# A cross-feature tower on one core: the squares' float32 matmul in three float32r passes, the rows' products on GpSimd

## The chip, the cores and the metric

The kernel runs on 1 core of a Trainium2 chip. The metric is the device time of one launch in microseconds, taken as the median of several runs; 940.34 us for the kernel before. Its engines are TensorE (matmuls, PE in the profile; PEld is its weight load), VectorE (DVE), ScalarE (ACT), GpSimd (POOL) and SyncE (SP, which issues DMAs).

## The reference

512 rows are looked up in 32 tables, 32 numbers each. Two layers of feature crossing follow, each summed over the 32 dimensions at the end, then a small MLP. Cut to what matters:

```python
e = jnp.stack([tbl_0[ids[:, 0]], ..., tbl_31[ids[:, 31]]], axis=1)      # (512, 32, 32)
prev, outs = e, []
for W in (filter_0, filter_1):                                           # (1, 1024, 128), (1, 4096, 128)
    z = jnp.einsum('bhd,bmd->bhmd', e, prev).reshape(b, -1, d)
    prev = jax.nn.relu(jnp.einsum('bpd,pn->bnd', z, W[0]))
    outs.append(prev)
z = jnp.sum(jnp.concatenate(outs, axis=1), axis=-1)                      # (512, 256)
h = jnp.maximum(jnp.concatenate([z, dense_ctx], axis=1) @ W_top1 + b_top1, 0.0)
y = jnp.maximum(h @ W_top2 + b_top2, 0.0) @ W_top3
```

## The kernel before

**Groups and steps.** The batch is 4 tiles of 128 rows, the 32 dimensions 8 groups of 4: 32 groups, `n` or `g`, of 512 columns (4 dimensions x 128 rows). Each group has 16 steps `s`. A step does two PSUM banks of the second layer, of three matmuls each: high part of the maps times high part of the filter (L251), high times low (L252), low times high (L255), all in float32r. ScalarE takes the first bank of a step (4 scaled copies into `prod`, L430; GpSimd adds those up), VectorE the second (4 multiply-adds into `acc`, L608 and L611). Both sorts of bank are rings of three: TensorE fills a bank when the engine behind it has freed the one three steps earlier.

**The first layer of the next group** runs between these banks, by tables of steps (`SUMS_AT`, `L1_AT`, `TURN_AT`, ...). It uses that a product of two fields comes from the square of their sum. At steps 0, 3, 6 and 9 a matmul with a 0/1 matrix sums the pairs of fields (`pair_sums`, L234) into the bank `ps_u`; ScalarE squares the bank (`square`, L408) into `squares`; at steps 4, 7, 10 and 13 TensorE multiplies the squares with the filter (`pairs_layer1`, L244) in plain float32. At step 13 ScalarE and VectorE take the relu's high and low parts (`high_part` L412, `low_part` L544), and TensorE waits for the low part at the last matmul of the next group's first bank.

**The rows two groups ahead** are staged in `xn`: ScalarE writes the embedding's high part (`x_high_part`, L391, step 1), VectorE the products of the fields (`make_tail`, L528, step 1) and the low parts (`x_low_part` L533, step 2; `tail_low_part` L538, step 5). At step 12 TensorE transposes them (`turn`, L226) into `ps_u`, which the pair sums have left by then, and ScalarE copies them out (`evacuate`, L401).

**GpSimd**, in its order: in each quarter `c` of a group the gathers due (`gather`, L179; groups 0 to 20), then, once ScalarE's four steps are there, a pair addition of 1024 elements (L190) and a sum of 512 (L193); after the four quarters the `fold` of 1024 (L200). **VectorE** finishes the group before at steps 7, 8 and 10 (`finish`: L563 adds GpSimd's fold into `acc`, L567 adds the halves, L575 adds the relu into the sum over dimensions); in groups 9, 17 and 25 it also folds a finished tile for the MLP (`fold_tile`).

Each engine works through its instructions in the order of the program, and waits on semaphores; the waits in these functions are all there are. Group 0's first layer is done before the loop, and the MLP at the end.

Of the kernel before, what the change touches and what calls it, by code (L numbers as in the profile page):

```python
# [39 lines left out]
X_HIGH_AT, T_HIGH_AT, HIGH_AT = 1, 4, 13  # L40
TAIL_MADE_AT, X_LOW_AT, T_LOW_AT, LOW_AT, S1_AT = 1, 2, 5, 13, 15
FINISH_AT = {7: 0, 8: 1, 10: 2}
FOLD_AT = {4: 0, 11: 1, 12: 2, 14: 3}
FIRST_GATHERS = 12
# [22 lines left out]
def cin_tower(nc, dense, ids, tables, w_top1, b_top1, w_top2, b_top2, w_top3, w0_a, w0_b, w1, out):  # L67
# [3 lines left out]
    with ExitStack() as ctx:  # L71
# [11 lines left out]
        squares = sb("squares", [P, KQ, D_GROUP * P])  # L83
# [3 lines left out]
        w0q = w0m_b  # L87
        w0t = sb("w0t", [P, MAPS])
# [49 lines left out]
        x_high, tail_made, tail_high, staged = map(sem, ("x_high", "tail_made", "tail_high", "staged"))  # L138
        turned, evacuated, summed, squared, l1_steps = map(sem, ("turned", "evacuated", "summed", "squared", "l1_steps"))
# [36 lines left out]
        def _(pool):  # L176
# [25 lines left out]

            nc.gpsimd.memset(ident[:, :], 0.0).then_inc(ident_steps, 1)
# [8 lines left out]
            for g in range(GROUPS):  # L212
                for c in range(D_GROUP):
                    for t, f in gathers_at(g, c):
                        gather(t, f)
                    add_products(g, c)
                fold(g)

        @block.tensor
        def _(pe):  # L220
            def turn(n):
                pe.wait_ge(staged, 2 * (n + 1))
                if n >= 1:
                    pe.wait_ge(squared, KQ * n)
# [4 lines left out]
            def pair_sums(n, kq):  # L229
                if kq == 0:  # L230
                    pe.wait_ge(evacuated, n + 1)
                elif n >= 1:
                    pe.wait_ge(squared, KQ * n + kq)
# [8 lines left out]
            def pairs_layer1(n, kq):  # L242
                pe.wait_ge(squared, KQ * n + kq + 1)
                nc.tensor.matmul(ps_c1[:, :], w0q[:, kq, :], squares[:, kq, :], start=False,  # L244
                                 stop=kq == KQ - 1).then_inc(l1_steps, 1)
# [89 lines left out]
            pe.wait_ge(w0_ready, 2)  # L335
# [25 lines left out]
        def _(act):  # L361
# [31 lines left out]
            def tail_high_part(n):  # L393
                act.wait_ge(tail_made, n + 1)
# [80 lines left out]
        def _(dve):  # L475
# [10 lines left out]
            for k in range(1, SHIFTS):  # L486
# [21 lines left out]
                                    op=ALU.subtract).then_inc(w0_ready, 1)  # L508
# [164 lines left out]
```

## Time and profile before

| what | value |
|---|---|
| median of 3 runs | 940.34 us (940.28 to 940.38) |
| the profiled execution | 940.1 us, its span 938.3 us |
| TensorE busy | 897.4 us (96%), weight loads 684.6 us (73%) |
| VectorE busy | 788.7 us (84%) |
| GpSimd busy | 710.8 us (76%) |
| ScalarE busy | 706.0 us (75%) |

The profile is of one execution; busy time is that in which an engine runs at least one instruction. A matmul's record is longer than the time until the next can start, so of TensorE the starts tell more than the durations. In the rows `out<-in` are the tiles that an instruction writes and reads, `x4` says that so many are merged, and what stands in brackets is idle time before it and who ended it.

### The profile page before, as it was taken

Reading aid. Unit: us, or ns where it says so; the run is one execution under the profiler, and the core shown is the slowest. Engines: PE = TensorE matmul, PEld = TensorE weight load, DVE = VectorE, ACT = ScalarE, POOL = GpSimd, SP = SyncE. Lnnn points to the kernel's source line nnn. Section 1 sums busy time; section 2 is a strip of 40 time slices with the busy share of each in tenths; the row PEclk is TensorE's granted clock in tenths of the full one; section 3 lists DMA queues with packets and bytes.
Section 4 is the critical chain, followed back from the end, with each engine's and each line's share of the span. In section 5 each row is a group of like instructions: output and inputs, shape, how many; then the busy total and the mean of one; then the engine's idle time right before and its main releaser. Section 6 shows DMA issues by size and latency. Waiting matters only on the chain.

```text
span 938.3 us, 13568 instructions
## 1 busy us (share of the span) xinstructions
PE 897.4 (96%) x3740; PEld 684.6 (73%) x3740; DVE 788.7 (84%) x2358; ACT 706.0 (75%) x2332; POOL 710.8 (76%) x422
## 2 busy tenths in 40 slices
PE   1299999999999999999999999999999999999999
PEld 0267777777777777777777777777777777777775
DVE  4058899898899998988998998889888998988891
ACT  3178787778788778787787787887877787887772
POOL 6777888888888888888888888877667676766672
PEclk9999999999999999999999999999999999999999
DMA  6000000000000000000000000000000000000000
GB/s 174 13 11 3 4 3 4 3 3 3 4 4 3 3 4 3 4 3 4 4 3 4 3 4 4 4 2 1 2 1 1 0 1 1 1 0 1 1 1 0
DMA packets 9332, 6.82 MB, mean 7 GB/s; under 512 B 4279, under 2 KB 7959, under 8 KB 9256
## 3 DMA queue, kind: packets, MB, share of 16 engines
q0 software_dynamic: 4096, 2.11, 1.5%
q1 hardware_dynamic: 4002, 3.28, 1.3%
q8 instruction: 29, 0.48, 0.2%
q10 hardware_dynamic: 1158, 0.57, 0.2%
q14 instruction: 47, 0.39, 0.1%
HBM read 5.95 MB, written 0.00 MB: 6 GB/s over the span
## 4 chain that ended last, share of the span: by engine, by line
PE 94%; POOL 3%; DVE 1%; issue 1%; DMA 1%; ACT 0%
PE bank L251 25%; PE bank L252 25%; PE bank L255 25%; PE bank L244 12%; PE bank L234 3%; POOL sb_emb L179 3%; PE bank L226 1%; PE bank L240 1%; PE bank L309 1%; PE bank L341 1%; DVE sb_acc L611 1%; PE bank L299 1%; PE bank L298 1%; PE bank L300 0%; DMA sb_ids<-ids 0%
## 5 line engine op out<-in xcount | busy, mean ns | idle before, releaser
L430 ACT ACTIVATE sb_prod<-bank,sb_emb 128x128 f32<-128x128 f32 x2048 | 584.6, 369 | 175.8 <-PE bank L255 173.2
L611 DVE SCALAR_TENSOR_TENSOR sb_acc<-bank,sb_emb,sb_acc 128x128 f32<-128x128 f32 x1792 | 502.4, 339 | 73.6 <-PE bank L255 73.6
L251 PE MATMUL bank<-sb_w_hi,sb_c_hi 128*128 128x512 f32 x1024 | 452.9, 442 | 1.3 <-DVE sb_acc L611 0.9
L190 POOL TENSOR_TENSOR sb_gpair<-sb_prod 128x1024 f32<-128x1024 f32 x128 | 312.7, 2443 | 167.7 <-ACT sb_prod L430 165.8
L255 PE MATMUL bank<-sb_w_hi,sb_c_lo 128*128 128x512 f32 x1024 | 401.5, 392 | 0.0
L252 PE MATMUL bank<-sb_w_lo,sb_c_hi 128*128 128x512 f32 x1024 | 401.1, 392 | 0.0
L251 PEld LDWEIGHTS bank<-sb_w_hi,sb_c_hi 128*128 128x128 f32 x1024 | 192.6, 188 | 68.5 <-DVE sb_acc L608 13.7
L252 PEld LDWEIGHTS bank<-sb_w_lo,sb_c_hi 128*128 128x128 f32 x1024 | 192.7, 188 | 66.8 <-issue 29.8
L255 PEld LDWEIGHTS bank<-sb_w_hi,sb_c_lo 128*128 128x128 f32 x1024 | 192.1, 188 | 42.7 <-DVE sb_c_lo L544 0.4
L193 POOL TENSOR_TENSOR sb_gsum<-sb_gpair 128x512 f32<-128x512 f32 x128 | 192.8, 1506 | 10.0
L179 POOL DMA_INDIRECT sb_emb<-tbl,sb_ids x128 | 127.6, 997 | 28.4 <-issue 17.2
L244 PE MATMUL bank<-sb_squares,sb_w0m_b 128*128 128x512 f32 x256 | 130.1, 591 | 0.0
L608 DVE TENSOR_SCALAR sb_acc<-bank,sb_emb 128x128 f32<-128x128 f32 x256 | 76.7, 339 | 14.8 <-PE bank L255 14.7
L200 POOL TENSOR_TENSOR sb_gfold<-sb_gsum 128x1024 f32<-128x1024 f32 x32 | 77.0, 2407 | 2.5
L408 ACT ACTIVATE sb_squares<-bank 128x512 f32<-128x512 f32 x128 | 78.3, 614 | 0.6 <-PE bank L234 0.6
L563 DVE TENSOR_TENSOR sb_acc<-sb_acc,sb_gfold 128x1024 f32<-128x1024 f32 x32 | 68.5, 2139 | 4.8 <-POOL sb_gfold L200 4.8
L244 PEld LDWEIGHTS bank<-sb_squares,sb_w0m_b 128*128 128x128 f32 x256 | 48.2, 188 | 11.5 <-issue 0.9
L234 PE MATMUL bank<-sb_xt,sb_pick 112*128 112x512 f32 x128 | 50.2, 396 | 0.7 <-ACT sb_xt L401 0.7
L533 DVE TENSOR_TENSOR sb_xn<-sb_emb,sb_xn 128x128 fp32r<-128x128 f32 x32 | 45.8, 1431 | 3.3 <-ACT sb_xn L391 3.3
L528 DVE TENSOR_TENSOR sb_tail_raw<-sb_emb 128x64 f32<-128x64 f32 x32 | 14.7, 459 | 22.9 <-DMA sb_emb<-tbl,sb_ids 22.9
L391 ACT ACTIVATE sb_xn<-sb_emb 128x128 fp32r<-128x128 f32 x32 | 14.8, 461 | 20.0 <-DMA sb_emb<-tbl,sb_ids 20.0
L234 PEld LDWEIGHTS bank<-sb_xt,sb_pick 112*128 112x128 f32 x128 | 24.0, 188 | 5.7 <-ACT sb_xt L401 0.8
(68 smaller groups left out, 304.4 us busy)
## 6 DMA issues: line engine op xcount, KB each, us to landing
sb_emb<-tbl,sb_ids POOLq DMA_INDIRECT x128, 2.4
sb_wt<-W_top SPq DMA_DIRECT2D x2, 512.0 KB
sb_w0m<-w_a ACTq DMA_DIRECT2D x1, 256.0 KB
sb_w0m_b<-w_b ACTq DMA_DIRECT2D x1, 256.0 KB
sb_ids<-ids SPq DMA_DIRECT2D x1, 64.0 KB, 3.1
sb_wt_d<-W_top SPq DMA_DIRECT2D x1, 32.0 KB
sb_dense<-dense_ctx SPq DMA_DIRECT2D x1, 32.0 KB
sb_w0t<-w_a ACTq DMA_DIRECT2D x1, 24.0 KB
```

The lines of the kernel that those rows point to most:

```text
L179: nc.gpsimd.indirect_dma_start(out=emb[:, t, f, :], out_offset=None, in_=tables[f], in_offset=bass.IndirectOffsetOnAxis(ap=ids_sb[:, t, f: ...
L190: nc.gpsimd.tensor_tensor(out=gpair[:, :], in0=both[:, 0:2 * BANK], in1=both[:, 2 * BANK:4 * BANK], op=ALU.add).then_inc(sums, 1)
L193: nc.gpsimd.tensor_tensor(out=gsum[:, c, :], in0=gpair[:, 0:BANK], in1=gpair[:, BANK:2 * BANK], op=ALU.add).then_inc(sums, 1)
L200: nc.gpsimd.tensor_tensor(out=gfold[:, :, :], in0=gsum[:, :, 0:BANK // 2], in1=gsum[:, :, BANK // 2:BANK], op=ALU.add).then_inc(folded, 1)
L234: nc.tensor.matmul(sums_bank(n, kq)[:, :], pick[0:ROWS, kq, :], xt[0:ROWS, n % 2, :], start=True, stop=True).then_inc(summed, 1)
L244: nc.tensor.matmul(ps_c1[:, :], w0q[:, kq, :], squares[:, kq, :], start=False, stop=kq == KQ - 1).then_inc(l1_steps, 1)
L251: nc.tensor.matmul(bank[:, :], hi, w1_hi[:, cols], start=True, stop=False)
L252: nc.tensor.matmul(bank[:, :], hi, w1_lo[:, cols], start=False, stop=False)
L255: nc.tensor.matmul(bank[:, :], lo, w1_hi[:, cols], start=False, stop=True).then_inc(full, 1)
L408: nc.scalar.activation(squares[:, kq, :], bank[:, :], ACT.Square).then_inc(squared, 1)
L430: last_product = nc.scalar.activation(prod[:, k % PROD_RING, cols], bank[:, cols], ACT.Copy, scale=emb[:, t, h, d0 + c:d0 + c + 1])
L611: ins = nc.vector.scalar_tensor_tensor(out=half, in0=source, scalar=x_h, in1=half, op0=ALU.mult, op1=ALU.add)
```

## The change

The first layer's float32 matmul of the squares is replaced by three float32r matmuls: high filter x high squares, low filter x high squares, high filter x low squares. For them the filter is split once, at the start, into `w0q_hi` and `w0q_lo`; the product of the two low parts is left out. The squares are split as they arise: ScalarE squares the bank in place, waits for that, and copies it to `z_hi` (float32r); VectorE subtracts `z_hi` from the bank into `z_lo`, a ring of two (`low_square`, after its own work of the same step, 0, 3, 6 or 9). What waited for `squared` before it wrote over the bank (`pair_sums`, `turn`) now waits for `low_squared`.

The staging of the rows two groups ahead, all but its ScalarE part, moves from VectorE to GpSimd: `make_tail` and `x_low_part` in the first quarter of a group and `tail_low_part` in the second, each behind the gathers and ahead of the quarter's additions. ScalarE's high part moves from step 1 to step 0. The first two groups' rows stay on VectorE, with semaphores of their own (`tail_first`, `staged_first`).

```diff
@@ -37,10 +37,11 @@
 SUMS_AT = {0: 0, 3: 1, 6: 2, 9: 3}
 L1_AT = {4: 0, 7: 1, 10: 2, 13: 3}
 TURN_AT = 12
-X_HIGH_AT, T_HIGH_AT, HIGH_AT = 1, 4, 13
-TAIL_MADE_AT, X_LOW_AT, T_LOW_AT, LOW_AT, S1_AT = 1, 2, 5, 13, 15
+X_HIGH_AT, T_HIGH_AT, HIGH_AT = 0, 4, 13
+LOW_AT, S1_AT = 13, 15
 FINISH_AT = {7: 0, 8: 1, 10: 2}
 FOLD_AT = {4: 0, 11: 1, 12: 2, 14: 3}
+Z_LO_RING = 2
...
-        squares = sb("squares", [P, KQ, D_GROUP * P])
+        z_hi = sb("z_hi", [P, KQ, D_GROUP * P], f32r)
+        z_lo = sb("z_lo", [P, Z_LO_RING, D_GROUP * P], f32r)
...
+        w0q_hi = sb("w0q_hi", [P, KQ, MAPS], f32r)
+        w0q_lo = sb("w0q_lo", [P, KQ, MAPS], f32r)
...
+            def make_tail(n):
+                if n % GROUPS_TILE == 0:
+                    pool.wait_ge(gathered[n // GROUPS_TILE], 16 * FIELDS)
+                if n >= 4:
+                    pool.wait_ge(staged, 2 * (n - 3))
+                else:
+                    pool.wait_ge(staged_first, 2 * (n - 1))
+                rows = x_rows(n)
+                nc.gpsimd.tensor_tensor(out=tail_raw[:, n % 2, :, :], in0=rows[:, :, 0:TAIL], in1=rows[:, :, TAIL:2 * TAIL],
+                                        op=ALU.mult).then_inc(tail_made, 1)
+
+            def x_low_part(n):
+                pool.wait_ge(x_high, n + 1)
+                nc.gpsimd.tensor_tensor(out=xn[:, n % 2, :, X_LO], in0=x_rows(n), in1=xn[:, n % 2, :, X_HI].bitcast(f32),
+                                        op=ALU.subtract).then_inc(staged, 1)
+
+            def tail_low_part(n):
+                pool.wait_ge(tail_high, n + 1)
+                nc.gpsimd.tensor_tensor(out=xn[:, n % 2, :, T_LO], in0=tail_raw[:, n % 2, :, :],
+                                        in1=xn[:, n % 2, :, TAIL_AT:TAIL_AT + TAIL].bitcast(f32),
+                                        op=ALU.subtract).then_inc(staged, 1)
...
                 for c in range(D_GROUP):
                     for t, f in gathers_at(g, c):
                         gather(t, f)
+                    if c == 0 and g + 2 < GROUPS:
+                        make_tail(g + 2)
+                        x_low_part(g + 2)
+                    if c == 1 and g + 2 < GROUPS:
+                        tail_low_part(g + 2)
                     add_products(g, c)
                 fold(g)
             def turn(n):
-                pe.wait_ge(staged, 2 * (n + 1))
+                if n < 2:
+                    pe.wait_ge(staged_first, 2 * (n + 1))
+                else:
+                    pe.wait_ge(staged, 2 * (n - 1))
                 if n >= 1:
-                    pe.wait_ge(squared, KQ * n)
+                    pe.wait_ge(low_squared, KQ * n)
...
                 elif n >= 1:
-                    pe.wait_ge(squared, KQ * n + kq)
+                    pe.wait_ge(low_squared, KQ * n + kq)
                 nc.tensor.matmul(sums_bank(n, kq)[:, :], pick[0:ROWS, kq, :], xt[0:ROWS, n % 2, :],
                                  start=True, stop=True).then_inc(summed, 1)
             def pairs_layer1(n, kq):
-                pe.wait_ge(squared, KQ * n + kq + 1)
-                nc.tensor.matmul(ps_c1[:, :], w0q[:, kq, :], squares[:, kq, :], start=False,
-                                 stop=kq == KQ - 1).then_inc(l1_steps, 1)
+                low = z_lo[:, (KQ * n + kq) % Z_LO_RING, :]
+                pe.wait_ge(squared, 2 * (KQ * n + kq + 1))
+                nc.tensor.matmul(ps_c1[:, :], w0q_hi[:, kq, :], z_hi[:, kq, :], start=False, stop=False)
+                nc.tensor.matmul(ps_c1[:, :], w0q_lo[:, kq, :], z_hi[:, kq, :], start=False, stop=False)
+                pe.wait_ge(low_squared, KQ * n + kq + 1)
+                nc.tensor.matmul(ps_c1[:, :], w0q_hi[:, kq, :], low, start=False, stop=kq == KQ - 1).then_inc(l1_steps, 1)
...
-            pe.wait_ge(w0_ready, 2)
+            pe.wait_ge(w0_ready, 1)
+            pe.wait_ge(w0_split, 2)
...
             def tail_high_part(n):
-                act.wait_ge(tail_made, n + 1)
+                if n < 2:
+                    act.wait_ge(tail_first, n + 1)
+                else:
+                    act.wait_ge(tail_made, n - 1)
...
             def square(n, kq):
                 k, bank = KQ * n + kq, sums_bank(n, kq)
                 act.wait_ge(summed, k + 1)
+                nc.scalar.activation(bank[:, :], bank[:, :], ACT.Square).then_inc(squared, 1)
+                act.wait_ge(squared, 2 * k + 1)
                 if n >= 1:
                     act.wait_ge(l1_steps, KQ * (n - 1) + kq + 1)
-                nc.scalar.activation(squares[:, kq, :], bank[:, :], ACT.Square).then_inc(squared, 1)
+                nc.scalar.activation(z_hi[:, kq, :], bank[:, :], ACT.Copy).then_inc(squared, 1)
...
             nc.vector.tensor_tensor(out=w0q[0:FIELDS, 0, :], in0=w0m[0:FIELDS, 0, :], in1=banks[2][0:FIELDS, 0:MAPS],
-                                    op=ALU.subtract).then_inc(w0_ready, 1)
+                                    op=ALU.subtract).then_inc(w0_steps, 1)
+            dve.wait_ge(w0_steps, 7)
+            nc.vector.tensor_copy(w0q_hi[:, :, :], w0q[:, :, :]).then_inc(w0_split, 1)
+            dve.wait_ge(w0_split, 1)
+            nc.vector.tensor_tensor(out=w0q_lo[:, :, :], in0=w0q[:, :, :], in1=w0q_hi[:, :, :].bitcast(f32),
+                                    op=ALU.subtract).then_inc(w0_split, 1)
...
             def make_tail(n):
-                t = n // GROUPS_TILE
                 if n == 0:
                     dve.wait_ge(most_gathered, 16 * WARM_AFTER)
-                if n % GROUPS_TILE == 0:
-                    dve.wait_ge(gathered[t], 16 * (FIELDS if t else FIELDS - WARM_AFTER))
-                if n >= 2:
-                    dve.wait_ge(staged, 2 * (n - 1))
+                    dve.wait_ge(gathered[0], 16 * (FIELDS - WARM_AFTER))
                 rows = x_rows(n)
                 nc.vector.tensor_tensor(out=tail_raw[:, n % 2, :, :], in0=rows[:, :, 0:TAIL], in1=rows[:, :, TAIL:2 * TAIL],
-                                        op=ALU.mult).then_inc(tail_made, 1)
...
+            def low_square(n, kq):
+                k, bank = KQ * n + kq, sums_bank(n, kq)
+                dve.wait_ge(squared, 2 * (k + 1))
+                if k >= Z_LO_RING:
+                    dve.wait_ge(l1_steps, k + 1 - Z_LO_RING)
+                nc.vector.tensor_tensor(out=z_lo[:, k % Z_LO_RING, :], in0=bank[:, :], in1=z_hi[:, kq, :].bitcast(f32),
+                                        op=ALU.subtract).then_inc(low_squared, 1)
...
                     if g + 1 < GROUPS:
+                        if s in SUMS_AT:
+                            low_square(g + 1, SUMS_AT[s])
                         if s == LOW_AT:
                             low_part(g + 1)
                         if s == S1_AT:
                             add_s1(g + 1)
-                    if g + 2 < GROUPS:
-                        if s == TAIL_MADE_AT:
-                            make_tail(g + 2)
-                        if s == X_LOW_AT:
-                            x_low_part(g + 2)
-                        if s == T_LOW_AT:
-                            tail_low_part(g + 2)
                     if g >= 1 and s in FINISH_AT:
...
             tail_low_part(1)
+            for kq in range(KQ):
+                low_square(0, kq)
             low_part(0)
             add_s1(0)
```

## Rows read from the trace of the kernel before

**Rows 1.** The page: shares of the span on the chain that ended last.

```profile
PE 94%; POOL 3%; DVE 1%; issue 1%; DMA 1%; ACT 0%
```

**Rows 2.** Windows: busy us per engine (PE, PEld, DVE, ACT, POOL), granted clock, DMA.

```profile
300.00:327.00 27.00, 27.00 (x114) 20.78 (x113) 25.98 (x76) 21.53 (x73) 22.23 (x14) 1.00 0.02 4
...
488.00:515.00 27.00, 27.00 (x115) 20.81 (x114) 24.47 (x73) 21.53 (x73) 22.37 (x14) 1.00 0.02 4
```

**Rows 3.** Timeline, TensorE, 475 to 486 us: start, duration (us), line, operation.

```profile
475.77 1.02 PE L244 MATMUL bank<-sb_squares,sb_w0m_b 128*128 128x512 f32 x2
...
476.86 0.40 PE L252 MATMUL bank<-sb_w_lo,sb_c_hi 128*128 128x512 f32 x1
...
478.02 0.39 PE L251 MATMUL bank<-sb_w_hi,sb_c_hi 128*128 128x512 f32 x1
...
479.40 0.44 PE L226 MATMUL bank<-sb_ident_r,sb_xn 128*112 128x128 f32 x4
...
485.88 0.39 PE L255 MATMUL bank<-sb_w_hi,sb_c_lo 128*128 128x512 f32 x1
```

**Rows 4.** Timeline, ScalarE, around 470 us.

```profile
470.13 0.61 ACT L408 ACTIVATE sb_squares<-bank 128x512 f32<-128x512 f32 x1
470.73 1.14 ACT L430 ACTIVATE sb_prod<-bank,sb_emb 128x128 f32<-128x128 f32 x4
```

**Rows 5.** Timeline, GpSimd, 470 to 482 us.

```profile
470.58 0.95 POOL L179 DMA_INDIRECT sb_emb<-tbl,sb_ids  x1
472.01 2.41 POOL L190 TENSOR_TENSOR sb_gpair<-sb_prod 128x1024 f32<-128x1024 f32 x1 [0.47 <-ACT sb_prod L430]
474.49 2.14 POOL L193 TENSOR_TENSOR sb_gsum<-sb_gpair 128x512 f32<-128x512 f32 x1
...
479.50 2.60 POOL L190 TENSOR_TENSOR sb_gpair<-sb_prod 128x1024 f32<-128x1024 f32 x1 [1.49 <-ACT sb_prod L430]
```

**Rows 6.** Groups of instructions, VectorE: busy us, mean ns of one; idle before.

```profile
L533 DVE TENSOR_TENSOR sb_xn<-sb_emb,sb_xn 128x128 fp32r<-128x128 f32 x32 | 45.8, 1431 | 3.3 <-ACT sb_xn L391 3.3
...
L528 DVE TENSOR_TENSOR sb_tail_raw<-sb_emb 128x64 f32<-128x64 f32 x32 | 14.7, 459 | 22.9 <-DMA sb_emb<-tbl,sb_ids 22.9
...
L538 DVE TENSOR_TENSOR sb_xn<-sb_tail_raw,sb_xn 128x64 fp32r<-128x64 f32 x32 | 21.9, 686 | 0.0
```

**Rows 7.** Single lines: duration ns min/median/max, first and last start.

```profile
L544 DVE SCALAR_TENSOR_TENSOR sb_c_lo<-bank,sb_c_hi x32: 673/680/693, 53.4 to 888.2; 128x512 fp32r<-128x512 f32 x32
...
L193 POOL TENSOR_TENSOR sb_gsum<-sb_gpair x128: 1265/1296/2147, 62.7 to 916.6; 128x512 f32<-128x512 f32 x128
...
L190 POOL TENSOR_TENSOR sb_gpair<-sb_prod x128: 2348/2405/2611, 60.3 to 914.1; 128x1024 f32<-128x1024 f32 x128
...
L563 DVE TENSOR_TENSOR sb_acc<-sb_acc,sb_gfold x32: 1224/2165/2269, 95.7 to 920.3; 128x1024 f32<-128x1024 f32 x32
```

**Rows 8.** Timeline, the first group before the loop, 49 to 53 us.

```profile
49.12 3.65 PE L244 MATMUL bank<-sb_squares,sb_w0m_b 128*128 128x512 f32 x8
...
49.90 1.08 ACT L408 ACTIVATE sb_squares<-bank 128x512 f32<-128x512 f32 x2
...
52.81 0.60 ACT L412 ACTIVATE sb_c_hi<-bank 128x512 fp32r<-128x512 f32 x1 [1.83 <-PE bank L244]
```

**Rows 9.** Timeline, VectorE, 472 to 480 us.

```profile
472.29 1.13 DVE L611 SCALAR_TENSOR_TENSOR sb_acc<-bank,sb_emb,sb_acc 128x128 f32<-128x128 f32 x4 [0.74 <-PE bank L255]
473.33 2.16 DVE L563 TENSOR_TENSOR sb_acc<-sb_acc,sb_gfold 128x1024 f32<-128x1024 f32 x1
...
476.46 0.73 DVE L567 TENSOR_TENSOR sb_c<-sb_acc 128x512 f32<-128x512 f32 x1
477.11 2.15 DVE L611 SCALAR_TENSOR_TENSOR sb_acc<-bank,sb_emb,sb_acc 128x128 f32<-128x128 f32 x8
479.18 0.68 DVE L575 SCALAR_TENSOR_TENSOR sb_s<-sb_c,sb_s 128x512 f32<-128x512 f32 x1
```

More of the change, by code:

```diff
@@ L137, in cin_tower @@
         w1_hi_ready, lo_staged, w1_lo_ready = map(sem, ("w1_hi_ready", "lo_staged", "w1_lo_ready"))
-        x_high, tail_made, tail_high, staged = map(sem, ("x_high", "tail_made", "tail_high", "staged"))
-        turned, evacuated, summed, squared, l1_steps = map(sem, ("turned", "evacuated", "summed", "squared", "l1_steps"))
+        x_high, tail_made, tail_high = map(sem, ("x_high", "tail_made", "tail_high"))
+        tail_first, staged_first, staged = map(sem, ("tail_first", "staged_first", "staged"))
+        turned, evacuated, summed, squared, low_squared, l1_steps = map(sem, ("turned", "evacuated", "summed", "squared", "low_squared", "l1_steps"))
+        w0_split = sem("w0_split")
         hi_ready, lo_ready, c1_free = map(sem, ("hi_ready", "lo_ready", "c1_free"))
@@ L201, in fold, with x_rows @@
                                         op=ALU.add).then_inc(folded, 1)
+            def x_rows(n):
+                t, d0 = n // GROUPS_TILE, D_GROUP * (n % GROUPS_TILE)
+                return emb[:, t, :, d0:d0 + D_GROUP].rearrange("p f d -> p d f")
+            def make_tail(n):
[17 more added lines that the diff above has]
+                                        op=ALU.subtract).then_inc(staged, 1)
             nc.gpsimd.memset(ident[:, :], 0.0).then_inc(ident_steps, 1)
@@ L519, in make_tail @@
             def make_tail(n):
-                t = n // GROUPS_TILE
                 if n == 0:
                     dve.wait_ge(most_gathered, 16 * WARM_AFTER)
-                if n % GROUPS_TILE == 0:
-                    dve.wait_ge(gathered[t], 16 * (FIELDS if t else FIELDS - WARM_AFTER))
-                if n >= 2:
-                    dve.wait_ge(staged, 2 * (n - 1))
+                    dve.wait_ge(gathered[0], 16 * (FIELDS - WARM_AFTER))
                 rows = x_rows(n)
                 nc.vector.tensor_tensor(out=tail_raw[:, n % 2, :, :], in0=rows[:, :, 0:TAIL], in1=rows[:, :, TAIL:2 * TAIL],
-                                        op=ALU.mult).then_inc(tail_made, 1)
+                                        op=ALU.mult).then_inc(tail_first, 1)
             def x_low_part(n):
@@ L533, in x_low_part @@
                 nc.vector.tensor_tensor(out=xn[:, n % 2, :, X_LO], in0=x_rows(n), in1=xn[:, n % 2, :, X_HI].bitcast(f32),
-                                        op=ALU.subtract).then_inc(staged, 1)
+                                        op=ALU.subtract).then_inc(staged_first, 1)
             def tail_low_part(n):
@@ L539, in tail_low_part @@
                                         in1=xn[:, n % 2, :, TAIL_AT:TAIL_AT + TAIL].bitcast(f32),
-                                        op=ALU.subtract).then_inc(staged, 1)
+                                        op=ALU.subtract).then_inc(staged_first, 1)
+            def low_square(n, kq):
[5 more added lines that the diff above has]
+                                        op=ALU.subtract).then_inc(low_squared, 1)
             def low_part(n):
```

## The prediction

> **What bounds the kernel now.** I read the chain of waits first, then the busy time of windows, then one group's timeline, engine by engine, and last the spread of single lines. The chain is TensorE for 94% of the span [rows 1], and a window of 27 us, about one group, shows TensorE busy for all 27.00 of it at granted clock 1.00, so 2.4 GHz [rows 2]. A matmul pass saved is therefore time saved, as long as nobody else becomes late. The same rows say who is next: VectorE is busy 24.47 of 27 us, GpSimd 22.37, ScalarE 21.53, and in a group that also folds a finished tile VectorE is busy 25.98 [rows 2]. VectorE's spare time is what the reader should keep in mind: 2.5 us a group, 1 us in three of the groups.
>
> **What TensorE gains.** The float32 matmul of the first layer (L244) is two records, but its price is read from starts: it starts at 475.77, and the second matmul after it at 476.86; less one ordinary matmul that is 0.86 us [rows 3]. Six float32r matmuls lie between the starts at 478.02 and 479.40, 0.23 us each [rows 3]. Three of those cost 0.69, so each replaced matmul gives 0.17 us. There are 4 for each of the 31 groups done inside the loop: 124 x 0.17 = 21 us. This is firm to some 2 us.
>
> **What the others are given.** *ScalarE*: a Square takes 0.60 us before the next instruction starts (470.13 to 470.73) [rows 4]. Now a Copy of the squared bank follows each Square, behind a wait for the Square's own completion. No row shows ScalarE waiting for itself; back to back it would be 0, and GpSimd, which does wait so, starts 0.07 us after its own end (472.01 + 2.41 to 474.49) [rows 5]. I take 0.07. That is 0.67 us more at steps 0, 3, 6 and 9, or 2.7 a group: 21.5 + 2.7 = 24.2 busy, of the 26.3 that a group would now take. It fits, with three banks of ring to absorb the bursts; but whatever comes behind a Copy on ScalarE is 0.67 us later, the products for GpSimd among it.
>
> *VectorE* gives up three instructions a group, 1.43, 0.46 and 0.69 us in the mean [rows 6], and gets four subtractions from a PSUM bank and one SBUF tensor. The nearest row is L544, of the same size and places: 673 to 693 ns, never disturbed [rows 7]. In busy time this is an exchange at nothing (2.6 us out, 2.7 in). But the new instructions stand at steps 0, 3, 6 and 9, each waits for ScalarE's Copy, and behind each are the instructions that free TensorE's banks.
>
> *GpSimd* gets the three operations. Its additions take 1296 ns for 512 elements and 2405 for 1024 [rows 7], so 2.17 ns an element and 0.19 us fixed: 0.33 us for 64 elements, 0.47 for 128, some 1.3 us a group with the gaps. It has 4 us spare. No row shows it reading with a stride, as two of the three must; this price is the lower end, twice it (2.6) the upper, and I take the lower as that of the only rows there are.
>
> *Start.* Group 0 has no other work beside it. There the Squares end at 49.90 + 1.08 = 50.98, and the first layer's output is read from 52.81, just behind L244's last pass at 49.12 + 3.65 [rows 8]. Four Copies (0.54 each, as the paired Squares) and four self-waits put the last Copy at about 53.4, one subtraction and one matmul follow, and the output is read at about 54.8: 2 us lost, between 1 and 4. The split of the weights into high and low halves is hidden in the wait for the first gathers; the end of the kernel has none of the changed work.
>
> **Where it comes back.** TensorE's transposes of the next rows (step 12) reuse the bank of the pair sums, so now they wait for VectorE's last subtraction, which stands behind VectorE's step 9. I follow the group around 472 us with the change put in.
>
> Before: ScalarE's step 7 starts at 470.73 [rows 4]; GpSimd gets its four products and starts the second pair addition at 472.01 [rows 5]; VectorE's step 7 starts at 472.29 and its first finish instruction (L563) at 473.33 [rows 9], so a step is 1.04. L563 reads two SBUF tensors, and GpSimd is reading SBUF: L563 ends at 475.49, 1.07 us after the addition's end at 474.42, though undisturbed it needs 1224 ns in all [rows 5, 7, 9]. GpSimd's next addition, at 474.49, takes 2.14 us instead of 1.30, to 1.14 after L563's end [rows 5, 7], and L567 ends 0.56 after that [rows 9]. So of these two engines whoever comes second waits until the other has finished. VectorE's step 9 is over at 477.11 + 1.04 = 478.15, and the transposes run at 479.40 [rows 3, 9]: 1.25 us of slack.
>
> After: ScalarE's step 7 is at 471.40, GpSimd's addition runs 472.67 to 475.08. VectorE's third subtraction waits for the Copy (471.42) and lets the next start at 472.05; step 7 lasts to 473.15, and L563 comes 0.5 us after the addition has begun instead of 1.3: it waits 1.9 us and ends at 476.15. Step 8 ends at 477.1; GpSimd's sum, held back by L563, runs to 477.3, so that L567 ends at 477.85; step 9 lasts to 478.8, and the subtraction (0.68) to 479.5. TensorE, two of the dearer matmuls lighter by then, would be ready at 479.06. With the handing over (0.1 to 0.15) it stands for 0.6 us. In groups without gathers GpSimd is free at 472.67, and this order is firm.
>
> Then VectorE's step 10 ends at 480.4 and L575 meets GpSimd's third pair addition (479.50 before [rows 5], about 479.15 now), which lasts to 481.55; L575 ends at 482.1, steps 11 to 13 run to 485.2, and the low part of the new maps (L544) is ready at 485.9. TensorE needs it at 485.88 before [rows 3], now at 485.88 - 3 x 0.17 + 0.6 = 485.97. Nothing is lost a second time, but nothing is left either.
>
> In the 20 groups that still gather (the issue at 470.58 lasts 0.95 us [rows 5]), GpSimd comes free at 471.53 + 1.3 to 1.4 = about 472.9, 0.25 us before L563. If its addition slips behind L563, L563 costs 1.1 us, but L567 then waits for the whole addition, the transposes wait 0 to 0.1, and L575 comes at 479.9, when the third addition, pushed to about 479.6, has just begun: the low part is ready near 486.4 and TensorE waits 1.1 us for it. So I take 0.75 a group in the mean: nearer 0.6, where the first order holds, than 1.1, where the second does. There are 29 groups with both L563 and a transpose: 29 x 0.75 = 22 us. In the three groups that also fold a tile, with 1 us of VectorE to spare before, I add 1 us each (0 to 2).
>
> **Sum**, against the profiled execution's 940.1 us (span 938.3 and 1.8 around it; the median of the runs shown is 940.34): 940.1 - 21 + 2 + 22 + 3 = 946.
>
> **The rivals.**
>
> *TensorE stays the bound* (faster). If L563, L567 and L575 find GpSimd between its additions, the wait at the transposes is at most 0.1 to 0.3 us: 940.1 - 21 + 2 + (0 to 9) = 921 to 930; anything below 0.5 us a group still ends as faster, up to 938. For it: the stalls are differences of sums of ten terms, each good to 0.05 us, and the order in the gather groups hangs on 0.25. Against it: without gathers both L563 and the addition follow ScalarE's Copy, so their distance of 0.5 us doesn't depend on phase. The break-even is (21 - 2 - 3) / 29 = 0.55 us a group.
>
> *The second order in every gather group* (slower). It needs GpSimd's three operations to take 0.3 to 0.6 us more than I priced, for the strided reads: 20 x 1.1 + 9 x 0.6 = 27 in place of 22, so 951. No row is for or against it. The Trainium skill speaks for it: its GPSIMD Engine Reference, Performance pitfalls for Q7 kernels, has SBUF reads with a step over 8 bytes cost about half more per element, and the embedding is read at 128 bytes, an estimate of 0.3 to 0.5 us more.
>
> *GpSimd is the late one* (slower still). At twice the price the groups with gathers stand at 22.4 + 2.6, plus the waits behind VectorE (0.8 to 2), of 26.3 us; ScalarE, which waits for the tail products at step 4 and for the ring of products at each chunk, then holds TensorE up. At 0.5 us above the forecast in 20 groups: 956.
>
> *ScalarE becomes the bound*, the self-wait being dear. It would need over 0.5 us a wait (24.2 + 4 x 0.5 = 26.2), seven times GpSimd's. Then 940 to 950.
>
> **How the numbers follow.** TensorE the bound, or stalls under 0.55 us: chance 0.40, 921 to 940, with 0.03 of it above 938.5. The forecast, 0.55 to 1.2 us a group: 0.40, its own range 940 to 959, with 0.13 below 942.2. The second order 0.09, GpSimd late 0.06, ScalarE 0.05. A difference under 0.2% (1.9 us) is about what a measurement of this kernel can tell from none. So faster 0.37, same 0.03 + 0.13 = 0.16, slower 0.47. The range leaves about a tenth at each side: from 927, stalls of 0.2 us a group, to 957, stalls of 1.1.
>
> **What would show it.** Right: TensorE idle for some 0.6 us at step 12, with the chain passing through the new VectorE subtraction; L563 near 3 us where it was 2.16 [rows 9], L575 well over the 0.68 of before [rows 9]; VectorE busy over 95%; the first-layer matmuls 0.23 us from start to start. Wrong: TensorE busy without gaps and groups of 26.3 us, then the waits between VectorE and GpSimd fell better than I placed them; GpSimd's new operations near 1 us, then it is GpSimd that is late; Copies starting much over 0.1 us after their Squares, then ScalarE.

## The result, and the profile after

The changed kernel takes 947.46 us (median of four runs, 947.08 to 949.02) against 940.31 for the kernel before beside it: a ratio of 1.008, 95% interval 1.0062 to 1.0097. It is slower by 7 us, where 946.0 was forecast. The profiled execution took 947.38 us, its span 945.6.

The page, busy time by engine and the chain of waits:

```profile
PE 879.9 (93%) x3868; PEld 703.1 (74%) x3868; DVE 846.1 (89%) x2398; ACT 772.8 (82%) x2460; POOL 749.5 (79%) x512
...
PE 60%; DVE 30%; issue 4%; POOL 3%; ACT 2%; DMA 1%; ACTq 0%
```

TensorE had 94% of the chain [rows 1]; now VectorE holds 30% of it. The same windows as in [rows 2]:

```profile
300.00:327.00 27.00, 26.27 (x118) 21.24 (x117) 26.62 (x76) 23.41 (x77) 23.29 (x17) 1.00 0.02 4
488.00:515.00 27.00, 26.27 (x118) 21.36 (x117) 25.65 (x74) 23.61 (x76) 23.57 (x17) 1.00 0.02 3
```

TensorE has holes (26.27 of 27) at a granted clock of 1.00, so 2.4 GHz, as before. VectorE's busy time is up by 1.2 us in the second window, although its new and removed instructions cancel. The waits (total us, times, longest) say where TensorE stands; each appears at TensorE and, with other bounds, at its weight load:

```profile
PE bank L266 <- DVE sb_z_lo L597: 17.7, 29, 0.8
...
PEld bank L294 <- DVE sb_acc L669: 7.1, 13, 1.1
...
PEld bank L298 <- DVE sb_c_lo L602: 3.2, 13, 0.5
```

L266 are the transposes: 29 waits of 0.61 us on the new subtraction L597 (`low_square`). The other two are the ring of VectorE's banks and the low part of the maps. In group 15, which starts at 462.93 and still gathers, GpSimd, VectorE and TensorE stand like this:

```profile
476.89 0.34 POOL L231 TENSOR_TENSOR sb_xn<-sb_tail_raw,sb_xn 128x64 fp32r<-128x64 f32 x1
477.17 2.40 POOL L196 TENSOR_TENSOR sb_gpair<-sb_prod 128x1024 f32<-128x1024 f32 x1
479.65 2.17 POOL L199 TENSOR_TENSOR sb_gsum<-sb_gpair 128x512 f32<-128x512 f32 x1
```

```profile
477.42 3.24 DVE L621 TENSOR_TENSOR sb_acc<-sb_acc,sb_gfold 128x1024 f32<-128x1024 f32 x1
...
483.33 0.68 DVE L597 TENSOR_TENSOR sb_z_lo<-bank,sb_z_hi 128x512 fp32r<-128x512 f32 x1
...
484.96 1.34 DVE L633 SCALAR_TENSOR_TENSOR sb_s<-sb_c,sb_s 128x512 f32<-128x512 f32 x1
```

```profile
483.03 0.39 PE L298 MATMUL bank<-sb_w_hi,sb_c_lo 128*128 128x512 f32 x1
484.15 0.48 PE L266 MATMUL bank<-sb_ident_r,sb_xn 128*112 128x128 f32 x4 [0.74 <-DVE sb_z_lo L597]
```

L621 (the old L563) starts 0.25 us after GpSimd's pair addition and ends 1.09 us after that has ended; GpSimd's next sum then takes 2.17 us, not 1.30 [rows 7]. The subtraction of step 9 is over at 484.01, ScalarE's copy for it (480.08 + 0.60) had been there for 2.65 us before it began, and the transposes start at 484.15 where, 0.23 us behind the matmul of 483.03, they could have started at 483.26. Last, single lines (ns, min/median/max), the two finish instructions that [rows 7, 9] show at 2.16 and 0.68 us, and GpSimd's new operations:

```profile
L621 DVE TENSOR_TENSOR sb_acc<-sb_acc,sb_gfold x32: 1226/3036/3535, 96.7 to 927.6; 128x1024 f32<-128x1024 f32 x32
...
L633 DVE SCALAR_TENSOR_TENSOR sb_s<-sb_c,sb_s x28: 691/1343/1703, 131.3 to 929.6; 128x512 f32<-128x512 f32 x28
...
L221 POOL TENSOR_TENSOR sb_tail_raw<-sb_emb x30: 411/426/440, 60.7 to 850.6; 128x64 f32<-128x64 f32 x30
...
L226 POOL TENSOR_TENSOR sb_xn<-sb_emb,sb_xn x30: 522/534/550, 61.1 to 850.9; 128x128 fp32r<-128x128 f32 x30
```

The three instructions that finish a group (L621, L625, L633) average 2.98 + 0.74 + 1.44 = 5.2 us in the changed kernel; undisturbed they need 1.22 + 0.69 + 0.68 = 2.6.

Not all groups are alike. From one group's first matmul (L294) to the next one's it is 27.1 us where GpSimd still gathers (group 15: 462.93 to 490.00) and 26.8 behind that (group 22: 654.01 to 680.80); in the kernel before it is 27.0 in both. The wait at the transposes is 0.68 to 0.75 us in the first sort and 0.40 to 0.43 in the second. Three groups, 10, 18 and 26, take 28.5 to 28.8 us. Each comes behind a group that folds a tile, and the last instruction of `fold_tile`, 0.27 us in the kernel before, stands in it behind a GpSimd addition (326.83 to 329.23); TensorE then waits for VectorE's bank:

```profile
327.20 2.17 DVE L649 TENSOR_TENSOR sb_w0m<-sb_s_half 128x128 f32<-128x128 f32 x1
```

```profile
330.46 0.50 PE L294 MATMUL bank<-sb_w_hi,sb_c_hi 128*128 128x512 f32 x1 [0.63 <-DVE sb_acc L669]
```

### The profile page after: what moved, and what is told of

It is laid out like the page before. It is cut to its first block, busy times and chain, and to the rows that moved or that the text cites. A ratio compares the mean times of both kernels' runs of the same rounds, so it can differ in the third digit from the quotient of the medians.

```text
span 945.6 us, 14209 instructions
## 1 busy us (share of the span) xinstructions
PE 879.9 (93%) x3868; PEld 703.1 (74%) x3868; DVE 846.1 (89%) x2398; ACT 772.8 (82%) x2460; POOL 749.5 (79%) x512
## 4 chain that ended last, share of the span: by engine, by line
PE 60%; DVE 30%; issue 4%; POOL 3%; ACT 2%; DMA 1%; ACTq 0%
PE bank L294 16%; PE bank L298 16%; PE bank L295 16%; DVE sb_acc L669 10%; DVE sb_acc L621 10%; POOL sb_emb L185 3%; DVE sb_z_lo L597 3%; DVE sb_c L625 2%; DVE sb_acc L666 2%; PE bank L274 2%; PE bank L288 2%; PE bank L285 2%; PE bank L286 2%; PE bank L266 1%; ACT sb_prod L479 1%
## 5 line engine op out<-in xcount | busy, mean ns | idle before, releaser
L294 PE MATMUL bank<-sb_w_hi,sb_c_hi 128*128 128x512 f32 x1024 | 403.5, 394 | 3.4 <-DVE sb_acc L669 3.0
L294 PEld LDWEIGHTS bank<-sb_w_hi,sb_c_hi 128*128 128x128 f32 x1024 | 192.5, 188 | 48.1 <-DVE sb_acc L669 7.1
L199 POOL TENSOR_TENSOR sb_gsum<-sb_gpair 128x512 f32<-128x512 f32 x128 | 201.9, 1577 | 10.0
L185 POOL DMA_INDIRECT sb_emb<-tbl,sb_ids x128 | 128.9, 1007 | 28.1 <-issue 16.9
L597 DVE TENSOR_TENSOR sb_z_lo<-bank,sb_z_hi 128x512 fp32r<-128x512 f32 x128 | 87.3, 682 | 15.3 <-ACT sb_z_hi L457 14.1
L621 DVE TENSOR_TENSOR sb_acc<-sb_acc,sb_gfold 128x1024 f32<-128x1024 f32 x32 | 95.5, 2984 | 4.8 <-POOL sb_gfold L206 4.8
L453 ACT ACTIVATE bank<-bank 128x512 f32<-128x512 f32 x128 | 80.6, 629 | 0.6 <-PE bank L274 0.6
L457 ACT ACTIVATE sb_z_hi<-bank 128x512 fp32r<-128x512 f32 x128 | 76.8, 600 | 4.1
L288 PE MATMUL bank<-sb_z_lo,sb_w0q_hi 128*128 128x512 f32 x128 | 50.1, 392 | 1.8 <-DVE sb_z_lo L597 1.8
L285 PE MATMUL bank<-sb_z_hi,sb_w0q_hi 128*128 128x512 f32 x128 | 50.4, 394 | 0.4 <-ACT sb_z_hi L457 0.4
L286 PE MATMUL bank<-sb_z_hi,sb_w0q_lo 128*128 128x512 f32 x128 | 50.0, 391 | 0.0
L633 DVE SCALAR_TENSOR_TENSOR sb_s<-sb_c,sb_s 128x512 f32<-128x512 f32 x28 | 40.4, 1444 | 0.0
```

What stands on the lines that cost most here:

```text
L185: nc.gpsimd.indirect_dma_start(out=emb[:, t, f, :], out_offset=None, in_=tables[f], in_offset=bass.IndirectOffsetOnAxis(ap=ids_sb[:, t, f: ...
L199: nc.gpsimd.tensor_tensor(out=gsum[:, c, :], in0=gpair[:, 0:BANK], in1=gpair[:, BANK:2 * BANK], op=ALU.add).then_inc(sums, 1)
L294: nc.tensor.matmul(bank[:, :], hi, w1_hi[:, cols], start=True, stop=False)
L453: nc.scalar.activation(bank[:, :], bank[:, :], ACT.Square).then_inc(squared, 1)
L597: nc.vector.tensor_tensor(out=z_lo[:, k % Z_LO_RING, :], in0=bank[:, :], in1=z_hi[:, kq, :].bitcast(f32), op=ALU.subtract).then_inc(low_sq ...
L621: nc.vector.tensor_tensor(out=acc[:, parity, :, :], in0=acc[:, parity, :, :], in1=gfold[:, :, :], op=ALU.add).then_inc(final_steps, 1)
```

## The experiments

Two theories stood against each other. By the first, the transposes are a deadline that came too early, and moving the deadline or the work in front of it gives the time back. By the second, VectorE is full from step 7 on, and its lateness only shows at the transposes.

**Transposes at step 14.** `TURN_AT = 12` becomes `14`, nothing else.

> The changed kernel with TensorE's transposes at step 14 instead of 12; nothing else moves. Theory (a deadline: the transposes stand 0.6 us each behind VectorE's last subtraction, which is late only because of what stands ahead of it): two steps later the subtraction is long done, the wait of the transposes is gone, and TensorE gets back 29 times about 0.77 us (0.61 of idle record and 0.16 by which the record before outlasts the next start): 925 us, between 922 and 930. Rival (VectorE is full: with its waits behind GpSimd it needs 27 us a group, wherever the deadline lies): the wait comes back at the low part of the maps or at the ring of banks, 941 to 948.

Measured 941.98 us, ratio 1.0018 (1.0009 to 1.0028). The wait at the transposes is gone; these took its place:

```profile
PEld bank L294 <- DVE sb_acc L669: 18.4, 50, 1.0
PEld bank L298 <- DVE sb_c_lo L602: 11.0, 31, 0.9
```

Of 22 us at the transposes 5.5 came back. The first theory falls for the deadline.

**Finish at steps 5, 7 and 8.**

```diff
-FINISH_AT = {7: 0, 8: 1, 10: 2}
+FINISH_AT = {5: 0, 7: 1, 8: 2}
```

> The changed kernel with VectorE's three finish instructions after steps 5, 7 and 8 instead of 7, 8 and 10; the transposes stay at step 12. Theory: the long addition no longer stands between the third and the last subtraction, only the two short ones do, so the transposes wait 0 to 0.2 us: 925 to 931. The long addition still meets a GpSimd addition, but another one, so its mean should change (2.0 to 2.5 us instead of 2.98). Rival (VectorE is full): 941 to 948, whatever the order.

Measured 942.03 us, ratio 1.0019 (1.001 to 1.0029). The transposes still wait, 13.5 us in 20 waits, and the wait of the finish changed its carrier: the first finish instruction fell to 1.68 us, and the second, 0.74 before, rose:

```profile
L625 DVE TENSOR_TENSOR sb_c<-sb_acc 128x512 f32<-128x512 f32 x32 | 73.1, 2285 | 0.0
```

The total is the rival's, but its "whatever the order" does not hold. Where GpSimd gathers, a group takes 27.4 us, more than the 27.1 of the changed kernel, and 19 of the 20 waits stand there. Without gathers it takes 26.2, for 26.8: there the three instructions take 1.9, 1.5 and 0.7 us (medians) instead of 2.9, 0.7 and 1.7, one microsecond less for the same work, and almost nothing is lost (26.12 is the time of a group that waits for nothing, see below).

**The staging alone.** The changed kernel with the squares in one fp32 pass again (no Copy, no `low_square`, no split filter).

> One part alone: the rows' products and low parts on GpSimd, the first layer in plain float32 as before the change. Theory: TensorE is the bound and GpSimd has the room, so 940 within 1.5 us. Rival (GpSimd's added operations cost time of themselves, by holding VectorE's long addition up or by coming late): 943 or more.

Measured 948.45 us, ratio 1.0091 (1.0075 to 1.0108): the theory misses, the rival holds. VectorE is *less* busy than before (763.7 against 788.7 us), and the kernel is 8 us slower. GpSimd's additions had moved against the finish instructions (min/median/max, ns):

```profile
L599 DVE TENSOR_TENSOR sb_acc<-sb_acc,sb_gfold x32: 1226/2660/3147, 95.5 to 928.1; 128x1024 f32<-128x1024 f32 x32
...
L611 DVE SCALAR_TENSOR_TENSOR sb_s<-sb_c,sb_s x28: 672/2421/2777, 129.0 to 930.1; 128x512 f32<-128x512 f32 x28
```

TensorE waits more often for VectorE's ring and for the low part, which stands behind the last of these (in the kernel before 10.2 us in 37 waits and 0.4 in one):

```profile
PEld bank L288 <- DVE sb_acc L647: 24.2, 86, 0.9
...
PEld bank L292 <- DVE sb_c_lo L580: 6.8, 19, 0.9
```

The loss stands in the groups that gather, mostly 27.4 us. In the last ten, without gathers, L599 and L611 are back at 2.16 and 0.68 us, and from group 22 on a group takes 27.0, as in the kernel before. ScalarE, too, now waits for GpSimd's tail products, 9.0 us in 18 waits, all in groups with gathers; TensorE's records name only VectorE, but no run takes this second delay away alone. Here an instruction that VectorE gave away did not come back as time: the engine that took it is the one that VectorE waits behind.

**The squares alone.** The changed kernel with the staging back on VectorE.

> The other part alone: the squares in three passes with the subtractions on VectorE, and the rows' staging left on VectorE too. Theory: VectorE then has 2.6 us of staging a group more than in the changed kernel, 1.5 of it waiting for GpSimd, where it has under 1 us to spare: 2 to 3 us a group more, 995 to 1040. Rival (the move to GpSimd is what costs the change its gain): 920 to 935.

Measured 1006.44 us, ratio 1.0699 (1.066 to 1.0738); VectorE is busy 921.7 us. Part of it is the clock: its mean is 0.97 to 0.985 in the four runs, against 1.00 in the changed kernel. The two halves of the change do not add up (8 and 66 us alone, 7 together): the squares need the room that the staging leaves.

**One reduction for two additions.** GpSimd writes its fold beside `acc`, and one `reduce_sum` replaces L621 and L625.

```diff
-nc.vector.tensor_tensor(out=acc[:, parity, :, :], in0=acc[:, parity, :, :], in1=gfold[:, :, :], op=ALU.add)
-nc.vector.tensor_tensor(out=c2[:, :, :], in0=acc[:, parity, :, 0:MAPS], in1=acc[:, parity, :, MAPS:2 * MAPS], op=ALU.add)
+nc.vector.reduce_sum(c2[:, :, :], acc[:, parity, :, :].rearrange("p d (k n) -> p d n k", n=MAPS),
+                     axis=mybir.AxisListType.X)
```

> The changed kernel with VectorE's two additions of the finish (L621 and L625) as one reduction over four slices of one tile, into which GpSimd now writes its fold: the same sums, 2048 elements read through one SBUF input instead of 1024 and 512 through two each. Theory (VectorE is late from step 7 to the next group's start because its two-input instructions stand behind GpSimd's additions; its own work fits): the reduction takes about 2.2 us (2048 elements at the 1.07 us per 1024 of the undisturbed part of L621) every time, instead of 3.72 in the mean, GpSimd's sums are no longer held up, TensorE waits neither at the transposes nor at the low part, and the time is 921 to 928. Rival 1 (VectorE's instructions are simply too many, or ScalarE's Copies too late): 938 to 947, since VectorE's undisturbed work gets no less. Rival 2 (a reduction is held by GpSimd as well): its mean is over 3 us and the time stays at 947.

Measured 950.11 us, ratio 1.0107 (1.009 to 1.0124). The price was wrong: the reduction takes 3.89 us and is no help. It was meant to tell waits from work and doesn't, since it added work; and the last finish instruction still reads two SBUF tensors and takes 1.33 us in the mean.

```profile
L620 DVE TENSOR_REDUCE sb_c<-sb_acc 128x512 f32<-128x2048 f32 x32 | 124.4, 3888 | 5.5 <-POOL sb_acc L205 5.5
```

**The staging alone, with that reduction.**

> The staging on GpSimd alone (plain float32 squares, 948.45 us) with the same reduction. Theory: those 8 us were VectorE standing behind GpSimd at the finish, until the low part came late for TensorE; without the two-input additions it is back at 940, between 938.5 and 941.5, where TensorE is the bound. Rival (GpSimd's added operations cost time by themselves, through ScalarE's wait for the tail products or the ring of products): 946 to 949.

Measured 957.42 us, ratio 1.0182 (1.0165 to 1.0199): the theory misses. The reduction costs the same 3.8 us, the last finish instruction takes 2.25 in the median, and ScalarE's waits for the tail products are there as before (10.1 us, 18 times), so the run doesn't tell these apart.

**Without the long addition.** In the changed kernel L621 becomes a copy of one element; the part of the sum that GpSimd makes is left out.

> The changed kernel without the addition of GpSimd's fold into VectorE's sums (L621 is replaced by the copy of one element), so the part of the second layer that GpSimd sums is left out. This takes the longest wait away and 1.2 us of VectorE's own work with it. Theory: 920 to 926; not below 919, since TensorE's own 26.3 us a group stand. Rival 1 (ScalarE's Copies are late for TensorE): 930 or more.

Measured 918.57 us, ratio 0.9767 (0.975 to 0.9783), a little below what was expected. TensorE has 88% of the chain, and no wait at the transposes, the ring or the low part reaches 3 us in total. A group takes 26.12 us with gathers (group 15: 451.30 to 477.42) and without; only 10 and 18, behind a fold, take 27.9:

```profile
451.30:477.42 26.12, 26.12 (x118) 21.53 (x117) 23.11 (x74) 23.44 (x77) 22.53 (x16) 1.00 0.02 4
```

So 26.12 us is TensorE's own time, ScalarE's Copies add nothing to it, and some 3 us of VectorE a group hold the 29 us between 918.6 and 947.5. Of these 3 us 1.2 are work and 1.8 a wait.

**The finish in PSUM.** To take away the wait and leave the work, the sum is made in the bank of the pair sums, so that only its first instruction reads two SBUF tensors (`parts` is that bank, as 4 x 128):

```diff
+FINISH_STEP, FINISH_N = 6, 4
+nc.vector.tensor_tensor(out=parts, in0=acc[:, parity, :, 0:MAPS], in1=acc[:, parity, :, MAPS:2 * MAPS], op=ALU.add)
+for i, part in enumerate((gfold[:, :, 0:MAPS], gfold[:, :, MAPS:2 * MAPS])):
+    nc.vector.tensor_tensor(out=parts, in0=parts, in1=part, op=ALU.add)
+nc.vector.scalar_tensor_tensor(out=s2[:, t, :], in0=bank[:, :], scalar=0.0, in1=s2[:, t, :], op0=ALU.max, op1=ALU.add)
```

> The closing additions of a group keep their work and lose their second SBUF operand. At the end of step 6, right behind the third low_square, VectorE adds the two halves of acc into the PSUM bank of the pair sums (free until the pair sums of step 9), adds the two halves of GpSimd's fold to it there, and adds its positive part to s2: four instructions of 512 elements, of which only the first reads two SBUF operands. Priced from rows: 0.69 + 3 x 0.68 = 2.73 us a group where nothing is waited for, against 1.22 + 0.69 + 0.68 = 2.6 us for the three that they replace, which measured 2.98 + 0.74 + 1.44 = 5.2 us in the changed kernel. Theory (VectorE is full because its instructions with two SBUF operands wait behind GpSimd's additions): the last three take 0.68 to 0.75 us each whatever GpSimd does, the first 0.7 to 1.2 us, 2.8 to 3.4 us together, some 2 us a group less; TensorE is the bound again, 919 to 928 us. Rival (VectorE is full by the length of its own work, and the waits only show who comes second): its work grows by 0.1 us a group, and the time stays at 941 to 950 us, with the later instructions longer than 0.75 us. Third case: the pair sums of step 9 now wait for the fourth instruction on TensorE, which would show as a wait of the pair sums and give 930 to 940 us.

Measured 980.86 us, ratio 1.043 (1.0412 to 1.0447). The prices are as expected, 1.02 + 2 x 0.70 + 0.69 = 3.1 us, and VectorE's busy time falls from 846 to 807 us. The third case decides, and harder than I had it: the pair sums wait for the bank, 57.1 us at their weight load in 30 waits, 1.9 us each in the mean.

```profile
PEld bank L275 <- issue: 57.1, 30, 4.6
PE bank L275 <- DVE sb_s L635: 34.4, 26, 3.8
```

They are not spread evenly. Most groups take 27.6 us; groups 9 and 17 take 32.7 and 33.2. There the first instruction, the one that reads two SBUF tensors, takes 2.75 us, TensorE stands for 4.2, and the granted clock falls to 0.50, the lower level of 1.2 GHz, at which matmuls start 0.43 us apart instead of 0.23:

```profile
322.64 0.77 PE L275 MATMUL bank<-sb_xt,sb_pick 112*128 112x512 f32 x1 [4.21 <-DVE sb_s L633]
```

```profile
320.50:327.30 6.80, 4.66 (x11) 3.73 (x12) 5.71 (x16) 2.32 (x6) 1.80 (x2) 0.50 0.01 2
```

Four such stretches, each at or right behind a wait of 3.55 to 4.24 us, make 24 us of this run, so part of its loss is the clock's.

**The same, and GpSimd folds once more**, to `gfold2` of 512 elements; three instructions are left to VectorE.

> As the run before it, and GpSimd folds its part once more (512 elements, 1.29 us a group by its second pair additions), so that VectorE has three instructions, 0.69 + 2 x 0.68 = 2.05 us a group. Theory: VectorE falls by another 0.7 us a group, which TensorE as the bound does not use, or nearly so: 917 to 923 us, and at most 5 us under the run before it. Rival: the addition on GpSimd is late for the closing step (its fold ended 0.7 us before the end of VectorE's step 3 in the changed kernel, the new one would end some 0.6 us after it, 4 us ahead of step 6) or pushes its pair additions so far that ScalarE waits for the products' buffer: then 925 us or more, with a wait on the sums in ScalarE's rows.

Measured 972.72 us, ratio 1.0349 (1.0329 to 1.0369), with the same wait of the pair sums (50.0 us, 30 times). The theory misses, and what the third instruction less is worth stays open.

**The kernel before with the finish in PSUM at step 6.**

> The kernel before with the closing step of the first of these three runs and nothing else of the change (squares in one fp32 pass, staging on VectorE). Theory: TensorE was the bound there and VectorE's waits were hidden, so the time stays within 938 to 941 us, although the closing step takes 1 us a group less (3.57 us in the kernel before). Rival: VectorE's waits already cost the kernel before something; then 930 to 937 us, and part of what the first run shows would be the closing step's own gain and not that of the split squares.

Measured 955.09 us, ratio 1.0158 (1.0141 to 1.0175). Here, too, the pair sums wait for the bank, with the four instructions in a row at step 6:

```profile
PEld bank L252 <- DVE sb_acc L613: 19.6, 66, 4.0
PEld bank L235 <- issue: 15.7, 30, 0.7
```

The 66 waits at VectorE's ring are no measure of the loss: the control at the end has as many, and loses nothing. Both expectations miss, and the run can't serve as the control that it was meant to be.

**The finish in PSUM, behind the last pair sums.** In the bank's other gap, between the last `low_square` and the transposes:

```diff
-TURN_AT = 12
+TURN_AT = 14
-FINISH_STEP, FINISH_N = 6, 4
+FINISH_AT, FINISH_N = {9: (0, 1), 10: (2,), 11: (3,)}, 4
```

> The closing additions in the pair sums' PSUM bank again (four instructions of 512 elements, the first alone with two SBUF operands), now behind the last low_square, at steps 9 (two), 10 and 11, with the transposes at step 14, so that the pair sums of step 9 wait for nothing of it. It is to be read against the run with the transposes at step 14 and the old closing step (941.98 us, where the three closing instructions took 2.92 + 0.74 + 1.52 = 5.2 us a group). In the run with the four at step 6 they took 1.02 + 2 x 0.70 + 0.69 = 3.1 us. Theory (VectorE is full because of its waits behind GpSimd, 2.1 us a group of them gone here, more than the 0.7 us a group by which the run with step 14 stays above TensorE's bound of 918.6 us): 919 to 927 us, the waits at the ring and at the low part under 8 us together (36 us in the run with step 14), the transposes waiting at most 5 us. Rival (any lateness of VectorE is made good somewhere, so the sum of its waits does not matter): 936 us or more, with TensorE waiting as long as before, at the transposes for the fourth addition or at the ring.

Measured 922.79 us (920.68 to 923.37), ratio 0.9811 (0.9794 to 0.9827): 17 us under the kernel before, 25 under the changed one. GpSimd's additions and the four instructions:

```profile
469.35 0.96 POOL L184 DMA_INDIRECT sb_emb<-tbl,sb_ids  x1
471.62 2.40 POOL L195 TENSOR_TENSOR sb_gpair<-sb_prod 128x1024 f32<-128x1024 f32 x1 [1.31 <-ACT sb_prod L481]
474.10 1.30 POOL L198 TENSOR_TENSOR sb_gsum<-sb_gpair 128x512 f32<-128x512 f32 x1
```

```profile
469.77 0.70 DVE L626 TENSOR_TENSOR bank<-sb_acc 128x512 f32<-128x512 f32 x1
470.58 0.70 DVE L632 TENSOR_TENSOR bank<-bank,sb_gfold 128x512 f32<-128x512 f32 x1
472.22 0.69 DVE L632 TENSOR_TENSOR bank<-bank,sb_gfold 128x512 f32<-128x512 f32 x1
473.85 0.69 DVE L638 SCALAR_TENSOR_TENSOR sb_s<-bank,sb_s 128x512 f32<-128x512 f32 x1
```

The second and the third addition meet GpSimd at 470.58 (between its operations) and at 472.22, in the middle of its pair addition; the last runs across the end of that addition, from 473.85. Neither side is longer for it. The waits of the run with step 14 shrink:

```profile
PEld bank L299 <- DVE sb_c_lo L604: 3.6, 5, 1.0
...
PEld bank L295 <- DVE sb_acc L674: 2.2, 5, 1.0
```

VectorE's own work in the finish is no less (2.79 us a group against 2.6), its waits are gone (2.4 us a group), and the time falls by 19 us against the run with step 14. That speaks for the waits and against the length of the work. A group takes 26.12 us, with gathers (group 15: 451.19 to 477.31) and without, as in the run without the long addition; behind the folds, whose instructions still read two SBUF tensors, it is 27.7 to 28.1. The steps of the finish moved as well, 9 to 11 for 7, 8 and 10, and this run doesn't separate the two. Moving alone helped little or not at all in the groups with gathers (26.8 us with the transposes at step 14, 27.4 with the finish at 5, 7 and 8); without gathers the second of these comes close, so there the steps could be enough.

**The control: the kernel before with this finish.**

> The kernel before with the closing step of the last run (four instructions in the pair sums' bank at steps 9 to 11, transposes at step 14) and nothing else of the change: squares in one fp32 pass, staging on VectorE. It tells how much of the 17 us by which that run beats the kernel before is the closing step's own. Theory (the kernel before was bound by TensorE, 124 fp32 products of 0.86 us, and its waits behind GpSimd cost nothing): 937 to 942 us, so that the 17 us are the split squares', let through by the closing step. Rival (the closing step pays by itself, for its waits held TensorE up in the kernel before too): 925 to 934 us.

Measured 939.89 us, ratio 0.9997 (0.9987 to 1.0007), TensorE with 94% of the chain.

```profile
PEld bank L252 <- DVE sb_acc L616: 16.9, 66, 1.3
```

The finish is worth nothing by itself: the 17 us are what the change saves, split squares and moved staging together, let through by it.

## Why the prediction was right

*What TensorE gains* was put at 21 us, firm to 2. A group takes 26.97 us in the kernel before and 26.12 where TensorE waits for nothing: 0.85 us less, 0.21 for each of the four matmuls instead of 0.17, and 26 us in 31 groups. That is more than the bound stated.

*Start*, 2 us: the first layer's output is read at 55.08, for 52.81 [rows 8], so 2.27.

*Where it comes back*, 22 us at the transposes. The record of the matmul ahead outlasts the next one's start by 0.16, so a wait of 0.61 is a loss of 0.77; 29 of them are 22.3. The chain of causes is the one drawn: L621 meets the addition shortly after it began and takes 3.0 us, GpSimd's sum is held back in turn, L633 meets the third pair addition (1.44 us for 0.68). Without gathers L621 comes 0.58 us into the addition (0.5 forecast) and the loss is 0.57 a group (0.6 forecast). With gathers it comes some 0.25 in, as forecast, and the first order holds in these groups too (in group 19, by the record, L621 starts 0.04 us ahead of the addition and still waits for all of it); but the loss is 0.89, where the prediction had 0.6 for this order and reached its mean of 0.75 by mixing in a second order at 1.1, which never came. So the mean of 0.77 is partly luck.

*The fold groups and the low part.* The folds were given 3 us, for want of spare time. They cost 5: 1.4 to 2.0 us in each of the three groups behind them, by the wait of L649 behind GpSimd. And VectorE's lateness costs a little at the ring, the pair sums and the low part, where the prediction had nothing: from 938.3 to 945.6 the span grew by 7.3 us, and 7.3 + 26.3 - 2.3 - 22.3 - 5 leaves 4. So the gain was 5 us too small and the losses 6, and they cancel: the total of 946 is right to 1.5 us by luck as well.

*GpSimd's three operations* were priced 0.33, 0.47 and 0.33 us and take 0.43, 0.53 and 0.33. The two strided ones are 0.16 us longer than the unstrided price. The Trainium skill's rule on strided reads (GPSIMD Engine Reference, Performance pitfalls for Q7 kernels: about half more per element) points the right way; the estimate of 0.3 to 0.5 us that I drew from it was too high (half of 192 elements at 2.17 ns is 0.21), and the second order did not come.

*The rivals.* TensorE as the bound is what the kernel becomes when 2.4 us of VectorE's waits a group go: 922.8 us, inside the rival's 921 to 930. GpSimd was not the late one: 749.5 us busy, and the only recorded wait for one of its sums is a single one of 4.8 us. ScalarE was not either: its Copy starts 0.03 us after its Square's end (479.44 + 0.61 to 480.08), for the 0.07 taken.

*VectorE's exchange at nothing* holds for busy time undisturbed: L597 takes 0.68 us. Of the signs named beforehand one came only in part: VectorE is busy 26.62 and 25.65 of 27 us in the two windows, 98.6% and 95.0%, but only 89% of the span.

## What to carry to other kernels

When a bound engine is relieved, list for every engine that comes near its limit not its work but its work and its waits behind others. A deadline moved here mostly passed such a lateness on, and an instruction brought forward helped only in the groups where it met the other engine less. Look for a form of the same instruction that doesn't meet the other engine at all (here one operand in PSUM), and for a gap in the life of the buffer that it needs: in one gap the same four instructions cost 33 us more than the changed kernel, some of it the clock's, in the other they gave back 25.

## What the runs showed of the hardware

**Who waits for whom.** VectorE's instructions with both inputs in SBUF and GpSimd's additions wait for one another; with one input in PSUM there is no trace of it, 64 additions in the bank at 690 to 700 ns each. GpSimd's sums, 1577 ns in the mean in the changed kernel, take 1299 in the version of 922.8 us. The Trainium skill says so beforehand (SBUF — State Buffer, Who interferes with whom): two SBUF inputs contend with GpSimd's reads, at most one doesn't outside the two-port modes, and a reduction never does. The runs agree in all three; the reduction is never under 3.69 or over 3.92 us.

**One SBUF input alone can be held.** The first group of a tile sets `s2` by a single-input instruction from SBUF, L631. It took 0.41 us in the kernel before and 0.95 to 1.41 in the changed one; there are four of them, and no run was made for it. The same section names this for such an instruction in a two-port mode.

**The reduction's price**: 2048 elements in 3.89 us, 1.9 ns each, read here with a step of 128 elements. The long addition makes 1024 sums in 1.22 us, 1.2 ns each.
